# A two-layer graph kernel: a split first load, twice the warming products, a regrouped score chain and a regrouped node cell

## The edit

The first piece of x is loaded in two halves, and ten products with the identity instead of five run ahead of the first centring. In the second layer the score sums of the last block are taken one bank after the other, the maximum over nodes is spread by three products with the identity and reduced on every partition, the last clamps of VectorE go to ScalarE, the support steps are dealt out anew (15 ahead of the units where 16 were), and blocks of h come back earlier. In the node cell the update gate's product is issued in each half behind the reset gate, the cell is n + z*h - z*n, and z*h is transposed into the output by products of its own. `at_y(k)` is the PSUM tile of the output, `zh` a tile of 128x512.

```diff
+        def piece_of(q):
+
+            return q if q < 2 else q // 2 + 1
...
-            for q in range(NX):
-                sp.dma_start(xts[:, q * TB:(q + 1) * TB], x_t[q]).then_inc(xt_in[q], 16)
-                sp.dma_start(xs[:, q * Q2:(q + 1) * Q2, :], x[q]).then_inc(x_in[q], 16)
+            for q in range(2):
+                sp.dma_start(xts[:, q * CW:(q + 1) * CW], x_t[0][:, q * CW:(q + 1) * CW]).then_inc(xt_in[q], 16)
+                sp.dma_start(xs[:, q * Q:(q + 1) * Q, :], x[0][:, q * Q:(q + 1) * Q, :]).then_inc(x_in[q], 16)
+            for q in range(1, NX):
+                sp.dma_start(xts[:, q * TB:(q + 1) * TB], x_t[q]).then_inc(xt_in[q + 1], 16)
+                sp.dma_start(xs[:, q * Q2:(q + 1) * Q2, :], x[q]).then_inc(x_in[q + 1], 16)
...
+                    sp.wait_ge(h1_stored, 16 * c)
+                    for k in range(C1 - 1):
+                        sp.wait_ge(part_summed, k + 1)
+                        h1_back(k)
...
-            sp.wait_ge(h1_stored, 16 * (C1 - 1))
-            for k in range(C1 - 2):
-                sp.wait_ge(part_summed, k + 1)
-                h1_back(k)
-
...
-            sp.wait_ge(part_summed, C1 - 1)
-            h1_back(C1 - 2)
-
-            sp.wait_ge(sums_done, 1)
+            sp.wait_ge(sums_done, 2)
...
+            act.wait_ge(d_in, 1)
+            act.activation(cols[:, :, S_COLS:S_COLS + H], d_all, ACT.Exp, bias=b76[:, 0:1], scale=1.0 / 16).then_inc(d_out, 1)
             act.wait_ge(g_in, 1)
             act.activation(g_all[:, :, :], g_all[:, :, :], ACT.Exp).then_inc(g_out, 1)
-            act.wait_ge(d_in, 1)
-            act.activation(cols[:, :, S_COLS:S_COLS + H], d_all, ACT.Exp, bias=b76[:, 0:1], scale=1.0 / 16).then_inc(d_out, 1)
...
-                for jt in range(act_tiles(n)):
+                for jt in range(Q):
...
-            for b in range(2):
+            def reset(b):
                 act.wait_ge(r_done, b + 2)
                 act.activation(rg[:, side(b)], at_r(b), ACT.Sigmoid, bias=brz[:, 1, 0:1]).then_inc(r_ready, 1)
-            for b in range(2):
+
+            def update(b):
+                act.wait_ge(z_done, b + 2)
+                act.activation(zg[:, side(b)], at_z(b), ACT.Sigmoid, bias=brz[:, 1, 1:2]).then_inc(z_ready, 1)
+
+            def candidate_half(b):
                 act.wait_ge(i_read, b + 2)
                 act.activation(new[:, side(b)], new[:, side(b)], ACT.Tanh, bias=bi[:, 1, 2:3]).then_inc(t_ready, 1)
-                act.wait_ge(z_done, b + 2)
-                act.activation(zg[:, side(b)], at_z(b), ACT.Sigmoid, bias=brz[:, 1, 1:2]).then_inc(z_ready, 1)
+
+            reset(0)
+            reset(1)
+            update(0)
+            candidate_half(0)
+            update(1)
+            candidate_half(1)
...
-                v.wait_ge(x_in[q // 2], 16)
+                v.wait_ge(x_in[piece_of(q)], 16)
...
-            v.wait_ge(sums_done, 1)
+            v.wait_ge(sums_done, 2)
             v.tensor_copy(est[:, 1, :], bank[1]).then_inc(est_dve, 1)
-            v.wait_ge(e_done, 1)
-            NB = Q * Q * H
             for b in range(2):
-                of = bank[3][:, b * NB:(b + 1) * NB].rearrange("p (i g h) -> p i g h", g=Q, h=H)
+                v.wait_ge(e_done, b + 1)
+                of = bank[3 + b][:, 0:Q * Q * H].rearrange("p (i g h) -> p i g h", g=Q, h=H)
                 to = e_all[:, b * Q * Q:(b + 1) * Q * Q, :].rearrange("p (g i) h -> p i g h", i=Q)
                 step(v.tensor_copy(to, of))
...
-            v.wait_ge(mx_turned, 1)
-            step(v.tensor_reduce(m3, bank[3][0:H, P:2 * P], AX.X, ALU.max))
-            v.tensor_scalar(dg, ident[0:H, 0:H], m3, None, ALU.mult).then_inc(dg_ready, 1)
+            v.wait_ge(mx_wide, 1)
+            step(v.tensor_reduce(top, bank[3][:, 0:H * P].rearrange("p (h n) -> p h n", h=H), AX.X, ALU.max))
+            v.tensor_tensor(d_all, e_all, top.unsqueeze(1).to_broadcast([P, T, H]), ALU.subtract).then_inc(d_in, 1)
             step(v.scalar_tensor_tensor(g_all[:, :, :], kf, -LN2_HI, by_head, ALU.mult, ALU.add))
             v.scalar_tensor_tensor(g_all[:, :, :], kf, -LN2_LO, g_all[:, :, :], ALU.mult, ALU.add).then_inc(g_in, 1)
-            v.wait_ge(mx_wide, 1)
-            top = bank[3][:, 2 * P:2 * P + H]
-            v.tensor_tensor(d_all, e_all, top.unsqueeze(1).to_broadcast([P, T, H]), ALU.subtract).then_inc(d_in, 1)
...
+                        if j == 0:
+                            low_part(0)
+                    whole_part(2)
...
-                    v.tensor_scalar(uw[:, row, :].bitcast(I16), uw[:, row, :], kb[:, o, row:row + 1], 0.0,
-                                    ALU.add, ALU.max).then_inc(vd_done, 1)
...
-            low_part(0)
-            whole_part(2)
...
-                clamped(n)
...
-            for b in range(2):
...
+            def gated(b):
...
-            for b in range(2):
+
+            def kept_part(b):
+                v.wait_ge(z_ready, b + 2)
+                v.tensor_tensor(zh[:, side(b)], h_t[:, side(b)], zg[:, side(b)], ALU.mult).then_inc(kept_half, 1)
+
+            def taken_part(b):
                 v.wait_ge(t_ready, b + 2)
-                step(v.tensor_tensor(cell_n[:, side(b)], h_t[:, side(b)], new[:, side(b)], ALU.subtract))
-                v.wait_ge(z_ready, b + 2)
-                v.tensor_tensor(cell_n[:, side(b)], cell_n[:, side(b)], zg[:, side(b)], ALU.mult).then_inc(mix_half, 1)
+                v.scalar_tensor_tensor(cell_n[:, side(b)], zg[:, side(b)], -1.0, new[:, side(b)],
+                                       ALU.mult, ALU.mult).then_inc(mix_half, 1)
+
+            gated(0)
+            gated(1)
+            kept_part(0)
+            taken_part(0)
+            kept_part(1)
+            taken_part(1)
             v.wait_ge(diag_in, 32)
             v.wait_ge(x1_kept, 16)
             for k in range(Q):
@@ -1130,7 +1136,7 @@
...
-            unread(5, bank[7], ident)
+            unread(10, bank[7], ident)
...
-            score_sums(C1 - 2, 4, 6)
+            score_sums(C1 - 2, 4, 8).then_inc(part_summed, 1)
             scores(NG - 2)
-            score_sums(C1 - 2, 6, 7)
             scores(NG - 1)
-            score_sums(C1 - 2, 7, 8).then_inc(part_summed, 1)
-            support(2)
-            score_sums(C1 - 1).then_inc(sums_done, 1)
-
-
-            pe.wait_ge(const_ready, 4)
+            support(3)
+            for b in range(2):
+                score_sums(C1 - 1, of=(b,)).then_inc(sums_done, 1)
+
+
+            pe.wait_ge(const_ready, 3)
             pe.wait_ge(drained, BANKS * C1)
-            support(2)
-            pe.wait_ge(est_act, 1)
-            pe.wait_ge(est_dve, 1)
             for b in range(2):
+                if b:
+                    pe.wait_ge(est_dve, 1)
+                else:
+                    pe.wait_ge(est_act, 1)
                 for it in range(Q):
-                    at = (b * Q + it) * Q * H
-                    last = pe.matmul(bank[3][:, at:at + Q * H], est[:, b, it * P:(it + 1) * P],
+                    last = pe.matmul(bank[3 + b][:, it * Q * H:(it + 1) * Q * H], est[:, b, it * P:(it + 1) * P],
                                      sel[:, :, :].rearrange("p g h -> p (g h)"), start=True, stop=True)
-            last.then_inc(e_done, 1)
-            support(2)
+                last.then_inc(e_done, 1)
+            support(3)
             pe.wait_ge(mx_ready, 1)
-            pe.transpose(bank[3][0:H, P:2 * P], mx, ident[:, :]).then_inc(mx_turned, 1)
-            support(2)
-            pe.wait_ge(dg_ready, 1)
-            pe.matmul(bank[3][:, 2 * P:2 * P + H], ones3[:, :], dg, start=True, stop=True).then_inc(mx_wide, 1)
-            support(2)
+            for k in range(H):
+                last = pe.matmul(bank[3][:, k * P:(k + 1) * P], mx[:, k:k + 1].to_broadcast([P, P]), ident[:, :],
+                                 start=True, stop=True)
+            last.then_inc(mx_wide, 1)
+            support(3)
...
-                    if jt < act_tiles(n):
-                        pe.wait_ge(va_done, act_tiles_before(n) + jt + 1)
-                    else:
-                        pe.wait_ge(vd_done, Q * n - act_tiles_before(n) + jt - act_tiles(n) + 1)
+                    pe.wait_ge(va_done, Q * n + jt + 1)
...
-                    support((16, 19, 22, 25, 27, 29, 31, T)[n + 1] - (16, 19, 22, 25, 27, 29, 31, T)[n])
+                    support((15, 18, 21, 24, 26, 28, 30, T)[n + 1] - (15, 18, 21, 24, 26, 28, 30, T)[n])
...
                 pe.matmul(at_in(b), wn[0][:, 2, :], n_t[:, side(b)], start=True, stop=True,
                           skip_group_check=True).then_inc(in_done, 1)
-            for b in range(2):
                 pe.wait_ge(r_ready, b + 2)
                 pe.matmul(at_z(b), wn[0][:, 1, :], n_t[:, side(b)], start=False, stop=True,
                           skip_group_check=True).then_inc(z_done, 1)
...
+            for b in range(2):
+                pe.wait_ge(kept_half, b + 1)
+                for k in range(2 * b, 2 * b + 2):
```

(46 more changed lines are left out.)

## What the kernel has to compute

```python
h = relu(layernorm(x))
x = x + L0(h, adj)               # graph attention, then elu
h = relu(layernorm(x))
x = x + L1(h, adj)

# L0: s[i,j] = leaky(a_src[j] + a_dst[i]) * mask; softmax over the mask; out = elu(w @ (h @ W.T))
# L1, with n = adj without its diagonal, dn = diag(adj) (node and edge matrix are the same):
node_support = n @ h
edge_output  = gru(node_support, h, edge weights)
edge_support = mean over 3 heads of softmax(leaky([hp, hm] @ a) where n > 0) * n @ (h @ W)
node_output  = gru(edge_support, h, node weights)
out = dn * edge_output + dn * node_output

def gru(x, h, ...):
    r = sigmoid(ir + hr); z = sigmoid(iz + hz); n = tanh(inn + r * hn)
    return (1 - z) * n + z * h
```

## Where the time went without the edit

| what | us |
|---|---|
| time, median of 3 runs (378.69 to 378.94) | 378.75 |
| the profiled execution's own time | 378.18 |
| its span on the slowest core (core 6) | 376.4 |
| PE / DVE / ACT busy in it | 365.4 / 304.9 / 279.8 |
| PE busy, granted clock, 0 to 6 us | 2.50, 1.00 |
| PE busy, granted clock, 265 to 287 us | 22.00, 0.92 |
| PE busy, granted clock, 287 to 300 us | 12.20, 0.87 |
| PE busy, granted clock, 365 to 376 us | 7.70, 1.00 |
| mask blocks: first issued at 17.1; landing after issue, the first two | 5.5 and 7.7 |
| mask blocks of 512 KB: first issued at 18.3; shortest landing after issue | 15.0 |

### Profiler output for the unedited kernel

One profiled execution on the slowest core, in us unless ns is written; L12 is line 12 of the kernel. 1 busy time (PEld: TensorE's weight loads), 2 busy tenths in 40 slices (PEclk: granted clock), 3 DMA queues, 4 the chain that ended last, 5 costly groups with the idle time before them and its releaser, 6 DMA issues.

```text
span 376.4 us, 8616 instructions; the slowest of 8 cores (373.9 to 376.4 us)
## 1 busy us (share of the span) xinstructions
PE 365.4 (97%) x3604; PEld 329.1 (87%) x3604; DVE 304.9 (81%) x555; ACT 279.8 (74%) x370; POOL 54.9 (15%) x74
## 2 busy tenths in 40 slices
PE   5999999999999999999999999999999999999986
PEld 4789999999999999999999999999544668697975
DVE  2778777778998877899977899887853999999944
ACT  2479666765788986777996877996461689999963
POOL 1150101003010012010002000002300111212510
PEclk9999999999999999999999999999988999999999
DMA  7899999999999999999999999030997733233200
GB/s 225 258 83 84 85 86 123 86 120 90 86 87 110 121 128 128 86 82 89 98 103 175 81 81 76 2 113 0 238 248 177 190 57 59 45 57 55 33 2 28
DMA packets 27526, 38.35 MB, mean 102 GB/s; under 512 B 4032, under 2 KB 16736, under 8 KB 27488
## 3 DMA queue, kind: packets, MB, share of 16 engines
q0 software_dynamic: 16048, 23.88, 63.6%
q1 hardware_dynamic: 11296, 13.79, 12.4%
q10 hardware_dynamic: 144, 0.13, 0.3%
HBM read 78.39 MB, written 2.38 MB: 215 GB/s over the span
## 4 chain that ended last, share of the span: by engine, by line
PE 86%; ACT 5%; DVE 5%; issue 2%; DMA 1%; DVEq 0%
PE banks L1235 57%; PE banks L1357 9%; PE banks L1257 4%; PE banks L1270 3%; ACT mask L665 3%; PE banks L1136 3%; PE banks L1145 2%; DVE w L911 2%; DMA h<-in_x_t 1%; PE banks L1198 1%; ACT rel L603 1%; PE banks L1177 1%; PE banks L1212 1%; PE banks L1312 1%; PE banks L1396 1%
## 5 line engine op out<-in xcount | busy, mean ns | idle before, releaser
L1235 PE MATMUL banks<-hx,w 128*128 128x129 f32 x2048 | 232.3, 275 | 0.9 <-DVE w L911 0.6
L1235 PEld LDWEIGHTS banks<-hx,w 128*128 128x128 f32 x2048 | 230.0, 192 | 2.2 <-DVE w L911 1.4
L911 DVE SCALAR_TENSOR_TENSOR w<-rel,scal,mask 128x1024 f32<-128x1024 f32 x127 | 164.8, 1311 | 32.0 <-PE banks L1235 26.4
L603 ACT ACTIVATE rel<-rrow,scal 128x1024 f32<-128x1024 f32 x96 | 117.1, 1237 | 25.8 <-DVE w L911 25.3
L665 ACT ACTIVATE mask<-mask,late 128x512 int16<-128x512 bf16 x94 | 58.6, 712 | 3.3 <-DVE mask L1039 2.8
L1357 PEld LDWEIGHTS banks<-mask 128*128 128x128 bf16 x768 | 44.6, 98 | 8.3 <-issue 3.9
L1357 PE MATMUL banks<-mask 128*128 128x129 f16 x768 | 48.9, 221 | 1.4 <-ACT mask L665 1.3
L603 ACT ACTIVATE rel<-banks,scal 128x1024 f32<-128x1024 f32 x31 | 37.2, 1205 | 14.7 <-DVE w L911 14.6
L431 POOL DMA_DIRECT2D mask<-in_adj_b x31 | 22.1, 722 | 135.6 <-DMA mask<-in_adj_b 132.8
L1039 DVE TENSOR_TENSOR mask<-m,est 128x2048 bf16<-128x2048 bf16 x23 | 29.2, 1268 | 0.0
L474 POOL DMA_DIRECT2D mask<-full x22 | 11.7, 532 | 71.9 <-DVE full L1013 71.9
(11 more groups left out here) (244 smaller groups left out, 266.5 us busy)
## 6 DMA issues: line engine op xcount, KB each, us to landing
mask<-in_adj_b POOLq DMA_DIRECT2D x31, 512.0 KB, 53.1
m<-mask POOLq DMA_DIRECT2D x4, 1024.0 KB, 7.3
mask<-full POOLq DMA_DIRECT2D x22, 129.0 KB, 2.2
h<-in_x_t SPq DMA_DIRECT2D x4, 512.0 KB, 9.2
xs<-in_x SPq DMA_DIRECT2D x4, 512.0 KB, 10.5
xg<-in_x SPq DMA_DIRECT2D x4, 512.0 KB, 10.0
mask<-h_d SPq DMA_DIRECT2D x4, 512.0 KB, 6.6
rrow<-r_d SPq DMA_DIRECT2D x3, 512.0 KB, 11.9
```

What stands on the lines that cost most here:

```text
L603: act.activation(rel[:, k % 2, :], rrow[:, c % 2, :] if c else wide, ACT.Relu, bias=nes[:, j:j + 1], scale=es2[:, j:j + 1]).then_inc(rel_d ...
L911: v.scalar_tensor_tensor(w[:, k % SLW, :], rel[:, k % 2, :], es[:, j:j + 1], mask[:, c, j, :], ALU.add, ALU.mult).then_inc(w_done, 1)
L1235: last = pe.matmul(acc[c % 2][it // PER][:, at:at + F1], w[:, k % SLW, it * P:(it + 1) * P], hx[:, j, 0:F1], start=j == 0 and it % PER == ...
```

## Forecast, written ahead of the run

Only the chain of waits was taken to count, with the aggregation between paced by TensorE and unchanged. Start 1.1 us saved, middle 1.2 saved, end 1.1 lost: net 1.2 saved, 377.5 us, range 375.8 to 379.2.

## Timing with the edit

New time over old: 1.0033, so close to no change.

The changed kernel is slower: 379.17 us (median of 22 runs, from 378.33 up) against 378.06 for the kernel before in as many runs. The ratio is 1.0033, 95% interval 1.0021 to 1.0046, or about 1.2 us. One execution of the kernel before (416.3 us) and two of the changed one (407.2 and 407.8), in which the cores of a die ran at a lower clock, are outside the ratio. The forecast was 377.5 us.

A forecast was written before the change was run, and what follows sets the result against it.

The forecast's parts named there:

- the start: Up to the mask blocks: earlier half piece of x and ten warming products save up to 3 us, 1.1 us counted.
- the middle: Score stretch: shorter maximum chain and half-wise sums, against three support steps and ScalarE's extra clamps; 1.2 us saved.
- the end: Node cell: update gate's product between the halves and z*h's transposed sums, against a shorter multiplication; 1.1 us lost.
- the tanh: Node cell: the second half's tanh, begun at 371.16, slips to about 371.85 behind the delayed reset.
- the failed step: Start: first products at the later rate, half a piece landing about 0.8 us earlier; 1.1 us counted as saved.
- the limit: Start: last pieces of x land when they did, VectorE nearly full behind them, mask blocks still start at 17.1 us.
- Its step on the landings: Start: half of x's first piece lands about 0.8 us earlier, as 512 KB took 1.6 us between two landings.
- The fear that three support steps would run at half rate: Middle: three support steps where two were, some at half the usual rate, could eat the middle's gain.
- The strongest way to the other side: Start under half a microsecond, slow supports eat the middle's gain, end costs 1.3 us: about 379.6 us; slower overall 0.18.

## Afterwards

### Why the prediction was wrong

The main cause of the slower time is the node cell. On every core of every trace the stretch from the last division's reciprocal to the end took 9.22 us with the old node cell and 10.99 with the new one, 1.77 us more. With only the update gate's products put back behind both halves it took 10.33, so 0.66 us are the order of the gates and 1.11 the products for z*h with the wait before them. The whole change lost about 1.2 us (ratio 1.0033, interval 1.0021 to 1.0046).

**The forecast** was 1.1 us saved at the start, 1.2 in the middle, 1.1 lost at the end: net 1.2 us faster, 377.5 us. The measured time of 379.17 us lies inside the stated range of 375.8 to 379.2, on the other side of the kernel before. Of the 2.4 us between a gain and a loss of 1.2, the end makes 0.7 and the start about 1.7: with 1.1 gained in the middle and 1.77 lost at the end, 0.6 us is left as lost at the start.

**The end: right in sign, a mis-sized term.** The prediction saw that the update gate's product, standing between the halves, delays the second reset gate, and put z*h's products on the path at 0.5 us, for one half only. The trace of the changed kernel has all eight on the path, 1.17 us with a wait of 0.3: from the update gate's second product to the end TensorE has no other pause, so the first half's products push everything behind them too. The shorter mix (one VectorE operation where two were, 0.42 us each) brought nothing, since it isn't what TensorE waits for now. The gates' order acted through TensorE and not through the tanh, by which the prediction had counted it: the reset gate's sigmoids of 0.48 us stand in TensorE's path twice, and the output's first sums (of the edge cell) begin 6.50 us after the last division's reciprocal where they began 5.63 after it. That 0.87 and the 1.17 us of z*h's products, less the 0.26 us for which TensorE waited for the mix before, make the 1.78; the term was put at 1.1.

**The start: the failed step.** The prediction took 0.8 us from half pieces that land earlier, and more from products at the full clock, and let VectorE and the mask take back all but 1.1. But the start waits for the third of the four plain pieces of x, which VectorE counts. From its landing a fixed row of VectorE, ScalarE and TensorE work leads to the first aggregation product: 14.1 to 14.4 us on all eight cores of the changed kernel, 14.2 on six of eight before. This piece landed at 15.38 us in the mean before and at 15.39 after, so faster products had nothing to gain on those cores. The prediction read the slowest core, one of the two on which TensorE's own products came last, and even there only by 0.8 us. It named the limit, last pieces that land when they did, and let the gain stand all the same.

Its step on the landings failed as well. The first half piece landed early (4.4 to 5.3 us) on four of eight cores, and there the ten warming products held the first centring back to 6.0 to 6.6. On the other four it landed at 6.8 to 7.0, where the whole piece had landed at 5.2 to 7.0, and the second half came at 7.2 to 9.9. The warming did work (1.45 us for the first centring in place of 2.05).

Without three of the four plain pieces the first aggregation came to 27.4 to 28.6 us on five cores, while the latest stood at 32.1: there TensorE's first products waited for x and ran at twice their later duration. The time was 2.4 us shorter than the changed kernel's, worked out for that chip.

The start not only saved nothing, it cost: with the old start the kernel took 379.70 us in the mean where the changed one comes to 380.7 or more on that chip, and on another 380.09 (worked out: start and cell of before, 378.32, plus the cell's 1.77) stand against 380.89 measured. That is 1.0 and 0.8 us, with a standard error of about 0.3 each. In the mean over cores it's only 0.3 to 0.4: the slowest core carries the rest. (In the first measurement of the changed kernel its slowest core lay 1.8 us above its mean core, in the later one 2.6, so this part isn't constant.) With five warming products again the changed kernel gained 0.4 us, with whole pieces 0.5, neither clear of 0.3; which half costs stays open.

One part of it is seen: with ten warming products and split pieces 25 of 96 core runs (one core in one execution) show a mean clock under 0.997, with five warming products 3 of 96. On one late core TensorE was busy for 2.7 of the 4 us from 8 to 12, waiting 1.3 us for x between products, and the granted clock was 0.78 there and 0.79 in the next 4 us. By the Trainium skill, TensorE: Matmul & The Clock Gate, section "HAM oscillation — how this bites in real kernels", a wait for data long enough makes the clock fall, and the work after it starts slowly. This trace agrees in that the fall stands behind waits for x, of 0.6 and 1.3 us. But that core's chain of waits went through the landing of plain x at 18.93 us, so there the fall isn't what costs. On two other late cores it did count: the slowest core with only the node cell put back (clock 0.50 from 12 to 16 us) and the slowest with only whole pieces put back reached the first aggregation 15.4 and 15.2 us behind the third plain piece, 1.0 to 1.3 us later than the rest. But the traces have only these two such cores in 40 with ten warming products, and with five and no fall there they have four in 32 (15.0 to 15.1 us), so this doesn't explain the 0.8 to 1.0 us.

The stream of x itself was fast: the same late core moved 398 and 292 GB/s in those two stretches. By the Trainium skill, HBM Reference, section "Specifications (TRN2)", two cores share an HBM domain and get about 358 GB/s each when both stream; 345, the mean of the two stretches, agrees. No run here had one core load alone, so the sharing itself isn't shown.

**The middle: right in size, in part by luck.** 1.2 us was forecast; the middle alone, with start and node cell of before, took 378.09 us against 379.55, ratio 0.9967 (0.9948 to 0.9987), which is 1.1 us by means and 1.5 by medians. It came by another way in part. On cores without a fall of the clock the score stretch went from 24.84 to 23.88 us, and the support step moved behind it gave back 0.46 (units 72.93 to 73.39): 0.5 net. The rest is the clock, which the sum of 1.2 did not contain: before, five of eight cores fell to a mean of 0.57 to 0.95 in 4-us stretches between 278 and 294 us, and the stretch took 26.4 to 28.1 us; with the regrouped scores it took 23.9 on all cores of all nine profiles. The fear that three support steps would run at half rate was wrong: six such products took 1.31 us, the full rate. What in the regrouping keeps the clock up wasn't tried.

**The strongest way to the other side** was named with 379.6 us: start under half a microsecond, end 1.3 lost, middle's gain eaten. Two of its three parts came, and the middle held; it had too small a chance.

### What to carry to other kernels

Before moving work into a tail, look whether the engine that ends the kernel pauses there at all: on an engine that runs back to back every added product costs its full length, and a shorter last step on another engine brings nothing. When the first work waits for a load, faster work before the load's end brings nothing either; find the landing from which the time to the next stage is the same on every core. Read the chain of more than one core: here the slowest core's went through TensorE and those of six others through a load. And compare the mean core beside the slowest: a stretch equal in the mean can still move the time by making one core late.

### What the runs showed of the hardware

- The same loads land at very different times on the eight cores: the last transposed piece of x between 15.4 and 18.4 us in one execution of the changed kernel, and between 15.5 and 20.2 in another. The later score stretch and the node cell agree to 0.03 us over all cores.
- The granted clock fell in the same short score stretch in five of eight cores and never after the regrouping, and more warming products brought falls at another place, between 8.7 and 16.4 us with split pieces and between 17.1 and 24.2 us with whole ones.
- A mean clock of 0.995 over 375 us looks like nothing, yet stands for some 4 us at half rate. Before, that cost 1.6 us of the score stretch, or 3.2 on the core with two falls. Units behind it were shorter on those cores (71.8 to 72.6 us against 72.9 to 73.2), so 0.4 to 2.0 us were left by the last division.
